# ScalarE's function tables loaded by hand: one set for exponential and logarithm, Silu's set around each Silu

### What does this kernel compute?

```python
xn = (x - mu) * rsqrt(var + LN_EPS) * norm_g + norm_b
x_ssm, z = split(xn @ in_proj_w.T)
x_ssm = silu(conv(x_ssm) + conv_b)
dt, B, C = split(x_ssm @ x_proj_w.T)
delta = softplus(dt @ dt_proj_w.T + dt_proj_b)
A = -exp(log_A)
def step(h, inp):                         # over 4096 tokens, 512 x 16 states
    dA = exp(d_t[:, :, None] * A[None, :, :])
    h = dA * h + (d_t * x_t)[:, :, None] * B_t[:, None, :]
    y_t = einsum('bds,bs->bd', h, C_t)
y = (y + x_ssm * Dp) * silu(z)
out = y @ out_proj_w.T + x
```

### Which lines change?

An instruction that loads a named table set is written by hand at the places below, and no load is then put in automatically. The set `natural_log_exp_and_others` has both Exp and Ln. Silu's set is loaded just ahead of each Silu, and the set of Exp and Ln just behind it. The attention stage loads `exp_and_others` once at its start; the experts go on with that.

```diff
+EXP_LN_SET = "natural_log_exp_and_others"
+SILU_SET = "silu_and_others"
+EXP_SET = "exp_and_others"
...
             def conv_silu(c):
                 act.wait_ge(conv_ready, CT * c)
+                nc.scalar.preload_act_table_set(SILU_SET)
                 nc.scalar.activation(xc[:, :, :], xc[:, :, :], ACT.Silu).then_inc(xc_ready, 1)
+                nc.scalar.preload_act_table_set(EXP_LN_SET)
...
             def gates(c):
                 act.wait_ge(z_ready, CT * (c + 1))
+                nc.scalar.preload_act_table_set(SILU_SET)
                 nc.scalar.activation(zs[:, :, :], zs[:, :, :], ACT.Silu).then_inc(zs_ready, 1)
+                nc.scalar.preload_act_table_set(EXP_LN_SET)
...
+            nc.scalar.preload_act_table_set(EXP_LN_SET)
             normal_input(0)
             normal_again(0)
...
             normal_again(1)
+            nc.scalar.preload_act_table_set(SILU_SET)
             for j in range(CT):
                 first_conv_output(j)
+            nc.scalar.preload_act_table_set(EXP_LN_SET)
             act.wait_ge(conv_steps, TAPS * (CT - FIRST_ON_PE))
             keep_halo()
             state_inputs(0)
...
         @block.scalar
         def _(act):
             act.wait_ge(consts, CONSTS)
+            nc.scalar.preload_act_table_set(EXP_SET)
             nc.scalar.activation(table_warm[:, :], gather[:, 0:1], ACT.Exp).then_inc(zeroed, 1)
```

### What does the profiler show before the change?

How to read it: one execution, slowest core, us unless ns; L and a number is a source line. 1 busy time by engine, 2 the same in 40 slices (tenths; PEclk the granted TensorE clock), 3 DMA queues, 4 the chain that set the end, 5 groups by cost and what they waited for, 6 DMA issues and landing times. The chain is left out here.

```text
span 1728.8 us, 22880 instructions; the slowest of 8 cores (1715.7 to 1728.8 us)
## 1 busy us (share of the span) xinstructions
PE 1290.1 (75%) x8380; PEld 503.4 (29%) x8380; DVE 1359.3 (79%) x1706; ACT 1013.1 (59%) x1731; POOL 872.2 (50%) x435
## 2 busy tenths in 40 slices
PE   5467676767777777767866455367799999996996
PEld 2122232322332322222322123212233333323664
DVE  3698998998998998998998995175689888871113
ACT  3667568668668668678577454204577777774220
POOL 3377787887887888888878884410000000000000
PEclk9696796996987987988978668657899999998998
DMA  3131332332242241321422331376300111000000
GB/s 81 39 83 54 62 86 63 74 104 75 63 103 82 73 108 60 112 85 45 122 62 73 99 91 50 102 175 163 118 28 29 38 37 32 25 1 1 1 0 12
DMA packets 71364, 117.07 MB, mean 68 GB/s; under 512 B 7997, under 2 KB 48325, under 8 KB 69717
## 3 DMA queue, kind: packets, MB, share of 16 engines
q1 hardware_dynamic: 70677, 114.05, 24.1%
q0 software_dynamic: 576, 1.57, 0.4%
HBM read 94.89 MB, written 20.71 MB: 67 GB/s over the span
## 5 line engine op out<-in xcount | busy, mean ns | idle before, releaser
L632 DVE TENSOR_TENSOR_SCAN mamba_hs<-m_bank,mamba_carry,mamba_dBx 128x512 f32<-128x512 f32 x512 | 621.4, 1261 | 26.3 <-issue 22.0
L509 POOL TENSOR_TENSOR mamba_hc<-mamba_hs,mamba_c_rows 128x2048 f32<-128x2048 f32 x127 | 587.6, 4626 | 86.7 <-DVE mamba_hs L632 54.9
L878 ACT ACTIVATE m_bank<-mamba_delta,mamba_a_neg 128x512 f32<-128x512 f32 x512 | 352.2, 690 | 288.0 <-DVE mamba_hs L632 285.7
L1483 ACT ACTIVATE attention_probs<-attention_bank 128x512 f32<-128x512 f32 x512 | 268.3, 602 | 179.6 <-PE attention_bank L1572 179.5
L618 DVE TENSOR_TENSOR mamba_dBx<-m_bank,mamba_dx 128x1536 f32<-128x1536 f32 (+1 forms) x128 | 247.3, 1932 | 21.1 <-PE m_bank L1113 20.9
L1135 PE MATMUL m_bank<-mamba_hc,mamba_ident 32*32 32x512 f32 x4096 | 172.8, 706 | 82.5 <-POOL mamba_hc L509 79.3
L1581 PE MATMUL attention_bank<-attention_kst,attention_qst 96*128 96x512 bf16 x512 | 206.6, 407 | 37.0 <-DMA attention_qst<-q_scratch 35.8
L1572 PE MATMUL attention_bank<-attention_qst,attention_kst 99*128 99x512 bf16 x512 | 194.9, 389 | 24.1 <-DMA attention_kst<-k_scratch 20.7
L1454 POOL COPY attention_vh<-attention_vtok 128x512 f32<-128x512 f32 x16 | 9.8, 612 | 390.7 <-PE attention_bank L1595 355.0
L1512 DVE TENSOR_REDUCE attention_mx<-attention_bank 128x1 f32<-128x512 f32 x256 | 160.4, 683 | 43.4 <-PE attention_bank L1581 43.4
L1512 DVE TENSOR_REDUCE attention_mx_early<-attention_bank 128x1 f32<-128x512 f32 x256 | 163.1, 683 | 33.6 <-PE attention_bank L1581 30.0
(11 more groups left out here) (194 smaller groups left out, 1532.9 us busy)
## 6 DMA issues: line engine op xcount, KB each, us to landing
mamba_c_rows<-rows_scratch SPq DMA_DIRECT2D x64, 512.0 KB, 4.6
mamba_b_rows<-rows_scratch SPq DMA_DIRECT2D x80, 256.0 KB, 5.9
k_scratch<-mamba_k_parts SPq DMA_DIRECT2D x48, 128.0 KB, 6.2
attention_kst<-k_scratch SPq DMA_DIRECT2D x16, 384.0 KB
mamba_xin<-in_x SPq DMA_DIRECT2D x8, 512.0 KB, 6.9
src_scratch<-mamba_srcc SPq DMA_DIRECT2D x8, 512.0 KB, 2.9
v_scratch<-mamba_xn SPq DMA_DIRECT2D x8, 512.0 KB, 6.0
attention_kst<-k_scratch SPq DMA_DIRECT2D x16, 256.0 KB
```

The source lines that it names most:

```text
L509: nc.gpsimd.tensor_tensor(hc[:, u % 2, :, :], hs[:, u % 2, :, :], c_rows[:, n % C_SLOTS, u % C_GROUP:u % C_GROUP + 1, :].broadcast_to((P, ...
L632: nc.vector.tensor_tensor_scan(hs[:, u % 2, ct, :], bank[:, DA_BANKS[n % 2], :], dBx[:, u % 2, ct, :], carry[:, u % NS, ct:ct + 1], ALU.mu ...
L878: nc.scalar.activation(bank[:, DA_BANKS[n % 2], :], delta[:, c % 2, ct, :], ACT.Exp, scale=a_neg[:, ct, s:s + 1]).then_inc(dA_ready, 1)
L1483: nc.scalar.activation(probs[:, n // 2 % NP, n % 2, :], bank[:, SCORES + n % RING, :], ACT.Exp, scale=float(HD) ** -0.5).then_inc(exp_done, 1)
```

### How long did it take before?

| what | value |
|---|---|
| time, median of 3 runs | 1728.26 us (1727.58 to 1733.06) |
| the profiled execution's own time | 1730.55 us |
| its span on the slowest core (core 7) | 1728.8 us |
| spans of the 8 cores | 1715.7 to 1728.8 us |
| busy: DVE / PE / ACT / POOL | 1359.3 / 1290.1 / 1013.1 / 872.2 us |
| scans, L632 | 621.4 us busy, 512 of 1261 ns |
| decays, L878 | 352.2 us busy, 512 of 690 ns; idle before them 288.0 us |
| ACT_TABLE_LOAD, 1283 ns each | 23 ahead of L878, 8 of L817 (Ln), 8 of L828 (Silu), 7 of L775 (Silu), 1 each of L736, L767, L810 |
| VectorE idle ahead of L600 until ScalarE's L817 | 12.5 us in 5 times, longest 11.4 |

### What was expected?

VectorE, 80 to 90% busy, was taken to bound the scan block. 1728.3 less 2.6 (before the first scan) and 7.5 (collisions) gave 1718 us; predicted 1718.5, 8 times in 10 between 1712 and 1726.

### What happened to the run time?

The kernel now needs 0.58% less time.

Over 15 runs of each kernel in turn the median is 1721.88 us (1717.07 to 1808.21) against 1732.25 us (1726.62 to 1820.1) before. The ratio is 0.9942 with a 95% interval of 0.9925 to 0.9959: the change takes off about 10 us (7 to 13). The profiled execution took 1722.38 us.

A forecast was written before the change was run, and what follows sets the result against it.

The forecast's parts named there:

- The loads that count: Scan block: 15 loads go, giving ScalarE 19 us, but only what stands ahead of something VectorE waits for counts.
- The lost collision: Softplus's delta add, per chunk: without the load GpSimd's half mostly clears VectorE's; 1.3 us in six of seven, 7 to 8 us.
- Two table loads before the first scan: Loads ahead of Exp and Ln before the first scan, hidden by nothing: 2.57 us come off the path.
- The loads around each Silu, and the moved ones: Silu loads stay, give nothing; moved ones fall into a TensorE wait behind first Silus and attention's start, computing only maxima.
- The strongest way to a slower kernel: Delta add: GpSimd's 4.5 us product goes first, VectorE waits some 4 us; about 3 us more a chunk, 1746 us; slower 0.04.

### Why was the prediction right?

The prediction named 1718.5 us from a baseline of 1728.3, a gain of 9.8 us; measured are 10 us (7 to 13). That the two are so close is in part luck, with an interval 6 us wide.

**The main cause.** A table load ahead of softplus's Ln delayed GpSimd's half of an elementwise add until it overlapped with VectorE's half. Both engines then take turns, and VectorE, which bounds this part of the kernel, was held for 2.3 to 2.6 us by an add that takes 1.20. With the load gone its seven adds fell from 15.9 to 9.2 us, and the stretch from the first to the last scan from 981.2 to 973.3. With that one load put back alone the adds took 15.9 us and the stretch 982.8; with the load put back and GpSimd's half cut to half the columns, 9.5 and 975.8. With GpSimd's half cut and no load they took 8.4 and 970.9. So VectorE's time in the adds hangs on when GpSimd's add ends: in each that was held it ended 1.08 to 1.09 us behind it. What the load put back costs beyond them, 2.7 us of idle time with the full add and 3.5 with the cut one, was not traced to its cause.

**The loads that count are those ahead of something VectorE waits for.** Right. Of 49 loads 34 stayed, ScalarE got 19.0 us back, and the time fell by about half of that. A load put back just behind the Ln cost nothing (972.7 us from first to last scan, against 973.3), though ScalarE was busy 8.8 us longer.

**The lost collision saves 1.3 us in about six of seven chunks, 7 to 8 us.** Right in kind and size: -7.9 us, of it 6.8 in the adds (48 of 56 had collided, which is six of seven a core) and 1.1 in idle time. GpSimd's add was forecast to end about half a microsecond behind the scans. In the chunk that the forecast was read from it ended 0.09 us before their recorded end, and VectorE's took its plain 1.20 us. In 22 of the 56 it came out as forecast: GpSimd's add reached 0.26 to 0.43 us into VectorE's, which then took 1.35 to 1.51 us.

**Two table loads before the first scan are worth 2.57 us.** Right, slightly small: the first scan began 3.0 us earlier on the mean core. On the slowest core the time from the start of the last Relu to that of the first Ln fell from 5.49 to 2.78 us, so two loads cost 2.71 and not 2.57. The difference is at the first of them: without it the Exp began 0.11 us before the recorded end of the Relu (51.83, and 51.26 + 0.68 = 51.94), and the load had kept them apart. The last Relu itself began 0.23 us earlier (51.26 for 51.49), which no term of the prediction had.

**The loads around each Silu, and the moved ones, give and cost nothing.** Nothing speaks against it, but no run tested it alone. Of the loads around Silu as many are left as before. The load behind the first Silus runs from 40.10 to 41.38, and ScalarE still waited 2.33 us for TensorE after it, where it had waited 3.75.

**The strongest way to a slower kernel** was that GpSimd, done earlier, takes its next product of 4.5 us ahead of VectorE's add. It didn't happen: at the same scan's end VectorE's add came first (291.41) and GpSimd's product was recorded from 291.63 with 5.39 us, of which 4.4 lie behind the end of VectorE's add. So it was in all 56 adds of the 8 cores: the product followed by 0.21 to 0.39 us, and no add took over 1.51 us. Had the load stayed and GpSimd's add been made short enough to end before the scans, I would expect the opposite order; that was not tried.

The Trainium skill states the turns as a rule: in "SBUF — State Buffer", section "Who interferes with whom", a VectorE instruction with two SBUF inputs contends with a GpSimd instruction that reads SBUF; the port pair that they share is an exclusive lock, and the order of issue decides who waits. The trace agrees: VectorE's add of two SBUF operands ended 1.08 us behind GpSimd's, while the scans and the multiplication by the PSUM row ran at their usual 1.26 and 1.7 to 2.3 us beside GpSimd's products.

The Trainium skill, in "ScalarE: Activation LUTs", section "What ACT_TABLE_LOAD costs", puts 2.66 us on every switch of the set, 1283 ns of load and about 1380 ns of drain. The load's 1283 ns are those of this trace; a drain of that length is not in it: in the kernel before, the activation behind the load at 55.69 started at 56.98, and the two loads together cost 2.71 us, where two switches at the page's figure would make an estimated 5.3.

### What carries over to other kernels?

An engine that is mostly idle can still hold the one that bounds the kernel, by setting when a third engine starts. So cost an instruction on such an engine by what it delays and what that will then overlap with, not by its length: the same load of 1.28 us, in seven chunks, cost 9.5 us in one place and nothing two instructions later.

When an instruction shows two lengths for the same shape (1.20 and 2.55 us here), look at what the other engine with access to the same operands' memory ran beside it, and compare end with end.

Where one table set holds all functions of an inner loop, load it by hand: here the automatic placement put a load ahead of each Ln and another ahead of the Exp behind it, 15 more in the kernel than by hand.

### What did the runs show of the hardware?

- VectorE, second in such a collision, ends a fixed time behind GpSimd: in the chunk shown 1.083 us in the kernel before, 1.082 with the load put back and 1.081 with the load and GpSimd's half cut, and 1.08 to 1.09 us in every one of these adds that took over 1.3 us, for overlaps from 0.26 to 1.48 us. The wait is inside the record of the instruction (1.20 us alone, 2.55 recorded), so it shows as a longer instruction and not as idle time.
- A table load of 1.28 us cost ScalarE 1.42 us between a Relu and an Exp that overlap by 0.11 us without it (start to start 1.99 and 0.57 us), and 1.29 us between an Exp and a Ln that don't (3.50 and 2.21 us).
- With GpSimd's add cut to half and no load, four of eight cores of one execution had a granted clock of 0.857 to 0.859 instead of 0.839 to 0.845 (means between TensorE's two levels of 1.2 and 2.4 GHz) and took 968 instead of 972 to 975 us between the scans, with the same instructions. Of all 40 core spans of this kernel 10 had 0.855 or more, against 2 of 104 with the full add. Cause open.
